# Moving the convolution's first transforms into the expert rounds, and the first half's additions and routing into attention rows 21 to 26

## The chip, the cores and the metric

The kernel runs on one core of a Trainium2 chip. Five engines work beside each other, each through its own list of instructions in order: TensorE (PE, matrix products), VectorE (DVE), ScalarE (ACT), GpSimd (POOL) and SyncE (SP, which here issues DMA transfers). They wait for each other on semaphores alone. The metric is the device time of one execution in microseconds (us).

## What is computed

Two transformer-like layers on x of shape (4, 1024, 128), all in float32:

```python
xn = layernorm(x)
x = x + causal_attention(xn) + top1_experts(xn)   # 8 experts of one matrix, capacity T/8, T = 4096
xn = layernorm(x)
u, v = xn @ Wu + bu, xn @ Wv + bv
h = filter_mlp(position_table) * exp(-0.01 * t)    # 1024 x 128
conv = irfft(rfft(v, 2048) * rfft(h, 2048))[:1024]
x = x + (u * conv) @ Wo + bo
p, i = top_k(softmax(xn @ Wg), 2)                  # 2 of 8 experts for each token
x = x + sum over k of p_k * (relu(xn @ W1[i_k] + b1[i_k]) @ W2[i_k] + b2[i_k])
```

The Fourier transforms are a radix-16 step over the 16 blocks of 128 positions, made by additions on VectorE, and then products with 128 by 128 matrices on TensorE, one set for each of 8 classes of frequencies (`KS`).

## The kernel before

The 4096 tokens are 32 tiles of 128. The program has three parts.

**Attention rows.** A loop over `n` from 0 to 31 runs on PE, ACT and DVE alike, one row of 128 queries in each step. In row `n` DVE takes the maximum of the scores of row `n + 1` (`row_max`), so PE's scores and ACT's exponentials are a row ahead; whatever DVE does before `row_max` holds up the next row. Tables of row numbers put the other work into this loop. From row 21 on DVE adds the first layer's experts to the finished tiles (`add_tiles`, with the statistics for the second layer norm): `ADD_BEFORE_MAX` names the rows where that stands before the maximum, `ADD_BEHIND_ROW` those where it stands behind the row. POOL turns the statistics of 8 tiles into the reciprocal deviation (`inverse_std`) and a bias; ACT normalises the tiles (`norm_rows`, table `NORM_AT`, line 1000); PE transposes them and multiplies them with the gate weights (`transpose_norms`, `gates`, rows `GATES_AT`); and DVE does the routing of the first half of the tokens (tiles 0 to 15) in 30 small steps (`routing1(0)`), placed by `ROUTING_BEFORE_MAX` and `ROUTING_BEHIND_ROW`. Step 12 gives the one-hot matrix, whose counts PE makes in row `COUNTS_AT`; the steps behind it wait for an exponential on ACT in that row (`second_exp`).

**Prelude.** When the routing has its slots, POOL sends the 16 tiles of the first half to their experts in DRAM, each twice (two experts a token): 32 indirect DMAs (`dispatch`, line 816; `slots<-row,slot`). SP waits for all of them (`wait_sent1(0)`) before it loads the first sorted rows (`xs<-slots`). Beside that PE computes v and u (16 units `vu`), the tokens and gates of the last 8 tiles (`t`, `g`), the counts of the second half's routing (`rc`) and the first half's 8 forward transforms (`fw`, 4 products of 256 columns each). DVE does the last normalisation, the 22 additions of the radix step (`radix_passes`), the second half's routing, and the 8 complex products with the filter's spectrum (`product`).

**Rounds.** 40 rounds of two tiles of sorted rows each (`PAIRS1`). In round `r` PE does the second product of the experts (`expert_out(r)`, psO), then a part of the convolution as `conv_at(r)` tells, then the first product of round `r + 1` (`expert_hidden`, psT) and the transposes of round `r + 2` (`expert_rows`, line 1397). ACT makes the relu (line 1100), for which the next `expert_out` waits. DVE writes the result (`ys`), POOL sends it back to DRAM (`send_back`, line 839), and between two of those also dispatches two tiles of the second half (`SCATTER_PIECES`) after `SCATTER_IN_PRELUDE` of them ahead of the rounds. The convolution has two halves (batches 0 and 1, 2 and 3): before, round 0 to 3 hold the inverse transforms of the first half, 4 to 7 the forward ones of the second, 8 to 11 its inverse ones (`FORWARD_AT`, `INVERSE_AT`), two a round; the output projections follow from round 14 and 21 (`BACK_AT`). One set of 8 matrices in SBUF (`mats`) is reloaded by SP from the forward to the inverse form and back, among the row loads.

## Time and profile before

| | us |
|---|---|
| Median of 3 runs (lowest, highest) | 494.16 (493.19, 494.60) |
| Profiled execution: its own time | 496.47 |
| Profiled execution: span from first to last instruction | 494.7 |

| engine | busy us | share of the span |
|---|---|---|
| PE | 374.0 | 76% |
| DVE | 289.3 | 58% |
| POOL | 238.8 | 48% |
| ACT | 226.4 | 46% |

The mean clock granted to TensorE was 0.914 of full speed. The busy shares are means over parts with different limits, and a busy PE is no PE at its peak. To learn what a change in one place is worth, one reads the chain of waits there (who ended last), then the timelines of the engines at that place, then windows of whole rounds.

### The profile page before, as it was taken

Reading aid. Unit: us, or ns where it says so; the run is one execution under the profiler, and the core shown is the slowest. Engines: PE = TensorE matmul, PEld = TensorE weight load, DVE = VectorE, ACT = ScalarE, POOL = GpSimd, SP = SyncE. Lnnn points to the kernel's source line nnn. Section 1 sums busy time; section 2 is a strip of 40 time slices with the busy share of each in tenths; the row PEclk is TensorE's granted clock in tenths of the full one; section 3 lists DMA queues with packets and bytes.
Section 4 is the critical chain, followed back from the end, with each engine's and each line's share of the span. In section 5 each row is a group of like instructions: output and inputs, shape, how many; then the busy total and the mean of one; then the engine's idle time right before and its main releaser. Section 6 shows DMA issues by size and latency. Waiting matters only on the chain.

```text
span 494.7 us, 7803 instructions
## 1 busy us (share of the span) xinstructions
PE 374.0 (76%) x2302; PEld 306.5 (62%) x2302; DVE 289.3 (58%) x786; ACT 226.4 (46%) x551; POOL 238.8 (48%) x246
## 2 busy tenths in 40 slices
PE   0778688989997966959997978888887778766620
PEld 0652256678775535737996867777776667756620
DVE  4955535753774697375688884478438772244105
ACT  1452143225334317335343065434557676687824
POOL 2502666212666423006666676666666455355640
PEclk9995768989999897797998989999999999999985
DMA  9999999537221250001111382444322215422407
GB/s 215 260 228 311 149 153 156 73 90 253 83 83 39 68 135 1 1 0 44 34 33 38 72 255 70 146 142 136 109 81 74 64 24 155 143 66 75 126 15 250
DMA packets 64745, 55.05 MB, mean 111 GB/s; under 512 B 6820, under 2 KB 56684, under 8 KB 64447
## 3 DMA queue, kind: packets, MB, share of 16 engines
q1 hardware_dynamic: 57888, 41.71, 36.5%
q0 software_dynamic: 6656, 12.51, 8.8%
q10 hardware_dynamic: 158, 0.33, 0.4%
q8 instruction: 19, 0.31, 0.3%
q14 instruction: 24, 0.19, 0.1%
HBM read 30.44 MB, written 25.27 MB: 113 GB/s over the span
## 4 chain that ended last, share of the span: by engine, by line
PE 50%; DVE 12%; ACT 12%; issue 11%; DMA 9%; POOL 3%; SPq 2%; ACTq 0%; POOLq 0%; DVEq 0%
PE psS L1139 20%; PE psO L1139 16%; PE psT L1139 10%; ACT hT L1100 7%; DMA slots<-row,slot 3%; POOL slots L816 2%; PE psT L1242 2%; DMA moe<-ys,xs 2%; DVE work L1698 2%; SPq L691 2%; ACT row L1000 1%; DMA moe<-ys,ring 1%; DMA work<-in_wvg 1%; DVE xres L1732 1%; DVE work L1681 1%
## 5 line engine op out<-in xcount | busy, mean ns | idle before, releaser
L816 POOL DMA_INDIRECT slots<-row,slot x64 | 70.9, 1108 | 57.2 <-DVE slot L1561 22.6
L839 POOL DMA_INDIRECT moe<-ys,xs x61 | 61.5, 1008 | 66.1 <-DVE ys L1724 19.1
L1139 PE MATMUL psO<-ring,hT 128*128 128x128 f32 x320 | 46.1, 288 | 45.0 <-ACT hT L1100 45.0
L1139 PEld LDWEIGHTS psO<-ring,hT 128*128 128x128 f32 x320 | 39.5, 194 | 53.2 <-issue 53.2
L1100 ACT ACTIVATE hT<-psT,ring 128x128 f32<-128x128 f32 x160 | 45.7, 368 | 45.5 <-PE psT L1139 45.4
L1862 DVE TENSOR_TENSOR ys<-psO,ring 128x256 f32<-128x256 f32 x40 | 17.0, 424 | 77.2 <-PE psO L1139 77.1
L1028 ACT ACTIVATE ring<-w 128x642 f32 x80 | 55.8, 762 | 1.0 <-issue 0.7
L829 POOL DMA_INDIRECT slots<-row,slot x32 | 32.1, 1004 | 45.1 <-DVE slot L1527 20.4
L993 ACT ACTIVATE work<-psT 128x512 f32<-128x512 f32 (+3 forms) x32 | 16.5, 516 | 72.0 <-PE psT L1242 72.0
L839 POOL DMA_INDIRECT moe<-ys,w x35 | 37.3, 1065 | 23.0 <-DVE ys L1862 9.1
L1139 PE MATMUL psT<-xsT,ring 128*128 128x128 f32 x320 | 42.3, 275 | 0.5 <-ACT xsT L1093 0.5
L1139 PE MATMUL psS<-work 128*128 128x512 f32 (+3 forms) x96 | 39.2, 520 | 4.4 <-DVE work L1691 3.0
L1139 PE MATMUL psO<-work 128*128 128x128 f32 x288 | 41.6, 296 | 0.0
L1139 PEld LDWEIGHTS psT<-xsT,ring 128*128 128x128 f32 x320 | 39.9, 192 | 1.3 <-ACT xsT L1093 0.7
L983 ACT ACTIVATE work<-psS,work 128x128 f32<-128x128 f32 (+7 forms) x32 | 23.7, 740 | 35.6 <-DVE work L1702 35.5
L1242 PE MATMUL psT<-cst,work 128*128 128x128 f32 x144 | 24.8, 304 | 19.0 <-ACT work L983 18.5
L1139 PEld LDWEIGHTS psO<-work 128*128 128x128 f32 x288 | 39.0, 212 | 0.0
L1242 PEld LDWEIGHTS psT<-cst,work 128*128 128x128 f32 x144 | 17.3, 154 | 30.3 <-ACT work L983 22.4
L1139 PE MATMUL psS<-xT,work 128*128 128x512 f32 x64 | 34.6, 691 | 0.8 <-ACT work L983 0.8
L1698 DVE TENSOR_REDUCE work<-psS 128x1 f32<-128x128 f32 (+7 forms) x32 | 23.9, 748 | 13.7 <-PE psS L1139 13.7
L1139 PE MATMUL psS<-work,mats 128*128 128x256 f32 x128 | 30.0, 393 | 0.0
L1139 PE MATMUL psS<-xT,mats 128*128 128x256 f32 x128 | 29.0, 379 | 0.0
(273 smaller groups left out, 757.1 us busy)
## 6 DMA issues: line engine op xcount, KB each, us to landing
slots<-xs SPq DMA_DIRECT2D x14, 516.0 KB, 18.2
mats<-in_iv SPq DMA_DIRECT2D x16, 256.0 KB, 4.0
xs<-slots SPq DMA_DIRECT2D x61, 64.5 KB, 1.9
w<-in_w SPq DMA_DIRECT2D x8, 321.0 KB
w<-slots SPq DMA_DIRECT2D x35, 64.5 KB, 1.9
xres<-in_x SPq DMA_DIRECT2D x4, 512.0 KB, 9.5
moe<-xs SPq DMA_DIRECT2D x4, 512.0 KB, 11.3
mats<-in_fw SPq DMA_DIRECT2D x1, 2048.0 KB, 10.5
```

The lines of the kernel that those rows point to most:

```text
L691: sp.dma_start(xres[:, J * g:J * (g + 1), :], xv[g]).then_inc(x_loaded[g], 16)
L816: pool.indirect_dma_start(slots1[:, :], bass.IndirectOffsetOnAxis(ap=(slot1, slot2)[k][:, i:i + 1], axis=0), row[:, i, :], None, bounds_ch ...
L829: pool.indirect_dma_start(dst[:, :], bass.IndirectOffsetOnAxis(ap=slots[:, i:i + 1], axis=0), row[:, i, :], None, bounds_check=bound, oob_ ...
L839: pool.indirect_dma_start(dst[:, :], bass.IndirectOffsetOnAxis(ap=row_slots[l][m][:, D:ROWW].bitcast(I32), axis=0), ys[:, n % UNROLL, :], ...
L983: act.activation(prob[n % 2][:, 0:(i + 1) * P], S[n % 2][:, :, :].rearrange("p a m -> p (a m)")[:, 0:(i + 1) * P], ACT.Exp, bias=negmax[:, ...
L993: act.activation(pT[n % 2][:, 0:k, :].rearrange("p j q -> p (j q)"), t_bank("p", n, 0)[:, 0:k * P], ACT.Copy).then_inc(pt_act, 1)
L1028: act.activation(pair_w[p % RING_PAIRS][:, t, :], w12[:, bass.ds(e, 1), :].rearrange("p e h -> p (e h)"), ACT.Copy).then_inc(e_w, 1)
L1100: last = act.activation(hT[:, k, :], TP[1][:, k * P:(k + 1) * P], ACT.Relu, bias=pair_w[p % RING_PAIRS][:, k // 2, B1_AT + k % 2:B1_AT + k ...
L1139: return pe.matmul(o, lhsT, rhs, start=start, stop=stop)
L1242: last = pe.transpose(t_bank("p", n, c)[:, (j - 4 * c) * P:(j - 4 * c + 1) * P], prob[n % 2][:, j * P:(j + 1) * P], ident)
L1698: dve.tensor_reduce(negmax[:, n:n + 1], S[n % 2][:, :, :].rearrange("p a m -> p (a m)")[:, 0:(n % J + 1) * P], X, ALU.max, negate=True).th ...
L1862: tt(ys[:, m:m + 2, :], O[p % 2][:, 0:2 * D].rearrange("p (t d) -> p t d", d=D), pair_w[p % RING_PAIRS][:, :, B2_AT:W_COLS], ALU.add).then ...
```

## The change

Three things move; no arithmetic is added or removed.

- **The convolution.** The 8 forward transforms of the first half and their 8 products leave the prelude for rounds 0 to 3. Every later stage moves back by four rounds or five: inverse transforms of the first half to rounds 4 to 7, the second half's forward ones to 8 to 11, its inverse ones to 12 to 15, the projections to 18 and 26. DVE's additions are dealt out anew (`RADIX_AT`); in the prelude 10 of the first 22 stand before the second half's routing, 4 in its middle and 8 behind it (before: 10 and 12). The matrices are reloaded from row load 15 on, three sets of 8 in a row.
- **The first half's additions and routing.** Tiles 0 to 7 are added behind row 21, tiles 8 to 15 in row 22 ahead of the maximum, tiles 16 to 23 only behind row 26 and in row 27. Tiles 0 to 15 are normalised and transposed one row earlier; the routing's 30 steps stand behind rows 24 (12) and 25 (10) and ahead of the maximum of row 26 (8); before, they lay in rows 26 to 28.
- **POOL.** The norm of tiles 16 to 23 is computed behind the sixth dispatch, the last two groups of four behind the tenth and the eighteenth (before: ahead of the dispatches, behind the fourth and the twelfth). Of the second half's 32 dispatches 6 stand ahead of the rounds (before: 12).

```diff
-GATES_AT = (24, 25, 29)
-NORM_AT = {23: [(0, 0), (0, 1)], 24: [(1, 0), (1, 1)], 27: [(2, 0)], 28: [(2, 1)]}
-COUNTS_AT = 27
+TOKENS_AT = (23, 24, 29)
+GATES_AT = (23, 24, 29)
+NORM_AT = {22: [(0, 0), (0, 1)], 23: [(1, 0), (1, 1)], 28: [(2, 0), (2, 1)]}
+COUNTS_AT = 25
-ADD_BEFORE_MAX = {22: (4, 8), 23: (12, 16), 25: (20, 24), 29: (24, 28), 31: (28, 30)}
-ADD_BEHIND_ROW = {21: (0, 4), 22: (8, 12), 24: (16, 20)}
-ROUTING_BEFORE_MAX = {26: 6, 28: 8}
-ROUTING_BEHIND_ROW = {26: 6, 27: 10, 28: R1_STEPS}
+ADD_BEFORE_MAX = {22: (8, 16), 27: (20, 24), 29: (24, 28), 31: (28, 30)}
+ADD_BEHIND_ROW = {21: (0, 8), 26: (16, 20)}
+ROUTING_BEFORE_MAX = {26: R1_STEPS}
+ROUTING_BEHIND_ROW = {24: 12, 25: 10}
-FORWARD_AT, INVERSE_AT, BACK_AT = (None, 4), (0, 8), (14, 21)
-RADIX_FIRST = 10
-RADIX_AT = {0: 6, 1: 6, 2: 5, 3: 5, 4: 1, 5: 1, 6: 1, 7: 1}
-RADIX_AT.update({r: 5 if r in (8, 9, 10, 14, 15, 16) else 4 for r in range(8, 21)})
+FORWARD_AT, INVERSE_AT, BACK_AT = (0, 8), (4, 12), (18, 26)
+RADIX_IN_ROUTING = (10, 4)
+RADIX_AT = {**{r: 2 for r in range(4)}, 4: 4, 5: 4, 6: 3, 7: 3, **{r: 2 for r in range(8, 12)}, **{r: 4 for r in range(12, 25)}, 17: 3, 25: 3}
-SCATTER_IN_PRELUDE, SCATTER_PIECES = 12, 2
-NORM_IN_SCATTER = (4, 12)
-FIRST_INV_MATS = {3: (0, 1), 5: (2, 3), 14: (4, 5, 6, 7)}
-INV_MATS_AFTER, FW_MATS_AFTER = 24, 16
+SCATTER_IN_PRELUDE, SCATTER_PIECES = 6, 2
+NORM_IN_SCATTER = (6, 10, 18)
+MATS_FROM = RING[1]
...
-            for g in range(B - 1):
+            def second_norm(g):
...
+            second_norm(0)
+            second_norm(1)
...
+            def norms_in_scatter(j):
+                if j == NORM_IN_SCATTER[0]:
+                    second_norm(2)
+                if j in NORM_IN_SCATTER[1:]:
+                    inverse_std(2 * B - 1, J // 2 * (NORM_IN_SCATTER.index(j) - 1), J // 2)
...
-            take(passes, RAD_F - RADIX_FIRST)
+            take(passes, RADIX_IN_ROUTING[1])
             finish(second_routing)
+            take(passes, RAD_F - sum(RADIX_IN_ROUTING))
             dve.wait_ge(hspec_done, 4)
-            for c in range(NC):
-                product(c)
```

POOL's list from its first dispatch to the second half's (`veps`, `rstd` are the norms; `128x8` a group of 8 tiles, `128x4` of 4; `COPY row<-cst` changes the token numbers for the second expert). Before:

```order
L816 DMA slots<-row,slot 10240x129 x4
L801 TENSOR_SCALAR veps<-mv 128x4
L803 TENSOR_TENSOR rstd<-veps,cst 128x4
L816 DMA slots<-row,slot 10240x129 x8
L801 TENSOR_SCALAR veps<-mv 128x4
L803 TENSOR_TENSOR rstd<-veps,cst 128x4
L816 DMA slots<-row,slot 10240x129 x4
L825 COPY row<-cst 128x8 x2
L816 DMA slots<-row,slot 10240x129 x28
```

The same stretch of POOL after the change:

```order
L815 DMA slots<-row,slot 10240x129 x6
L800 TENSOR_SCALAR veps<-mv 128x8
L802 TENSOR_TENSOR rstd<-veps,cst 128x8
L863 TENSOR_TENSOR veps<-mv,rstd 128x8
L865 TENSOR_SCALAR veps<-veps 128x8
L815 DMA slots<-row,slot 10240x129 x4
L800 TENSOR_SCALAR veps<-mv 128x4
L802 TENSOR_TENSOR rstd<-veps,cst 128x4
L815 DMA slots<-row,slot 10240x129 x6
L824 COPY row<-cst 128x8 x2
L815 DMA slots<-row,slot 10240x129 x2
L800 TENSOR_SCALAR veps<-mv 128x4
```

A norm of 8 tiles has come in among the dispatches, and the last norm of 4 tiles now stands behind 18 of them (its second instruction and 20 more dispatches follow).

PE's list where the prelude ends and the rounds begin (`psS<-work,mats` are transforms of the convolution, `psT<-cst,xs` the transposes of sorted rows, `psO<-ring,hT` is `expert_out`). Before:

```order
L1139 MATMUL psS<-wu,xT 128x128
L1139 MATMUL psS<-work,mats 128x256 x32
L1397 MATMUL psT<-cst,xs 128x128 x2
L1139 MATMUL psT<-xsT,ring 128x128 x4
L1397 MATMUL psT<-cst,xs 128x128 x2
L1139 MATMUL psO<-ring,hT 128x128 x4
L1139 MATMUL psS<-work,mats 128x256 x8
```

After the change:

```order
L1150 MATMUL psS<-wu,xT 128x128
L1410 MATMUL psT<-cst,xs 128x128 x2
L1150 MATMUL psT<-xsT,ring 128x128 x4
L1410 MATMUL psT<-cst,xs 128x128 x2
L1150 MATMUL psO<-ring,hT 128x128 x4
L1150 MATMUL psS<-work,mats 128x256 x8
L1150 MATMUL psT<-xsT,ring 128x128 x4
```

The 32 products of the forward transforms are gone from between the last u unit and the first sorted rows; the 8 products behind `expert_out` are inverse transforms before and forward ones after.

DVE's list behind row 24 and in row 25 after the change (`L1711` to `L1785` are a row's maximum and reciprocal, `L1729` its result; the others the routing's steps):

```order
L1553 SCALAR_TENSOR_TENSOR tables<-tables,cst 128x128
L1554 TENSOR_REDUCE best<-tables 128x16
L1555 TENSOR_TENSOR tables<-tables,best 128x128
L1556 TENSOR_TENSOR ohb<-tables 128x128
L1711 TENSOR_REDUCE work<-psS 128x1
L1715 TENSOR_SCALAR work<-work 128x1
L1785 RECIPROCAL work<-work 128x1
L1729 SCALAR_TENSOR_TENSOR xres<-psO,work,xres 128x128
L1514 TENSOR_REDUCE best<-tables 128x16
L1515 RECIPROCAL gate<-best 128x16
```

Before, this row held no routing:

```order
L1732 SCALAR_TENSOR_TENSOR xres<-ring,gate,xres 128x128 x4
L1736 BN_STATS stats<-xres 128x6 x4
L1740 BN_AGGR mv<-stats 128x2 x4
L1698 TENSOR_REDUCE work<-psS 128x1
L1702 TENSOR_SCALAR work<-work 128x1
L1772 RECIPROCAL work<-work 128x1
L1716 SCALAR_TENSOR_TENSOR xres<-psO,work,xres 128x128
L1494 TENSOR_REDUCE m<-lg 128x16
```

Four additions stood ahead of row 25's maximum (of row 26's scores), and the first routing step behind it; now the twelfth step stands ahead of that maximum and the thirteenth behind.

## Rows read from the trace of the kernel before

**Rows 1.** Chain that ended last, 277 to 283; columns: start us, us, what.

```profile
277.77 2.28 DMA slots<-row,slot
...
280.52 2.42 DMA xs<-slots
...
282.98 0.34 PE psT L1397
```

**Rows 2.** Timeline of TensorE; start us, us, line, operation, count, [idle before, releaser].

```profile
239.76 0.22 PE L1139 MATMUL psS<-biasb,pickb 96*128 96x128 bf16 x1
...
265.80 0.23 PE L1139 MATMUL psS<-biasb,pickb 96*128 96x128 bf16 x1 [3.13 <-DVE tables L1511]
...
268.02 14.76 PE L1139 MATMUL psS<-work,mats 128*128 128x256 f32 x64
...
286.75 2.04 PE L1139 MATMUL psO<-ring,hT 128*128 128x128 f32 x8 [1.59 <-ACT hT L1100]
```

**Rows 3.** Rounds 0, 5 and 12 by window; columns as headed.

```profile
core 0: us, PE busy (x) PEld busy (x) DVE busy (x) ACT busy (x) POOL busy (x), PEclk, DMA share, GB/s
286.75:295.16 8.41, 7.30 (x35) 6.49 (x35) 7.67 (x14) 3.87 (x11) 6.25 (x5) 0.80 0.96 281
...
322.36:329.16 6.80, 5.69 (x34) 5.08 (x35) 5.12 (x11) 2.67 (x9) 4.34 (x5) 1.00 0.51 147
...
369.97:373.32 3.35, 2.24 (x19) 2.04 (x19) 1.73 (x4) 2.67 (x9) 1.94 (x2) 1.00 0.27 77
```

**Rows 4.** Timeline of GpSimd, 182 to 278.

```profile
182.35 0.23 POOL L801 TENSOR_SCALAR veps<-mv 128x8 f32<-128x8 f32 x1 [13.27 <-DVE mv L1740]
...
184.93 0.25 POOL L865 TENSOR_SCALAR veps<-veps 128x8 f32<-128x8 f32 x1
...
221.51 1.12 POOL L816 DMA_INDIRECT slots<-row,slot  x1 [22.63 <-DVE slot L1561]
...
241.80 0.23 POOL L801 TENSOR_SCALAR veps<-mv 128x4 f32<-128x4 f32 x1 [1.66 <-DVE mv L1740]
...
277.77 0.97 POOL L816 DMA_INDIRECT slots<-row,slot  x1 [0.30 <-issue]
```

**Rows 5.** Timeline of VectorE, additions and routing, 174 to 221.

```profile
174.29 1.14 DVE L1732 SCALAR_TENSOR_TENSOR xres<-work,gate,xres 128x128 f32<-128x128 f32 x4 [1.24 <-DMA work<-moe]
...
179.98 1.13 DVE L1732 SCALAR_TENSOR_TENSOR xres<-work,gate,xres 128x128 f32<-128x128 f32 x4
...
182.10 1.19 DVE L1698 TENSOR_REDUCE work<-psS 128x1 f32<-128x1024 f32 x1
...
206.79 0.37 DVE L1494 TENSOR_REDUCE m<-lg 128x16 f32<-128x128 f32 x1 [3.71 <-ACT lg L1009]
...
211.68 0.29 DVE L1543 TENSOR_TENSOR ohb<-tables 128x128 bf16<-128x128 f32 x1
...
215.55 0.37 DVE L1501 TENSOR_REDUCE best<-tables 128x16 f32<-128x128 f32 x1 [2.34 <-ACT em L1018]
...
220.44 0.17 DVE L1561 CAST slot<-m 128x16 int32<-128x16 f32 x1
```

**Rows 6.** Timeline of ScalarE, attention rows 23 and 24.

```profile
183.51 1.11 ACT L983 ACTIVATE work<-psS,work 128x1024 f32<-128x1024 f32 x1 [2.67 <-DVE work L1702]
...
192.89 3.18 ACT L1000 ACTIVATE row<-xres,veps,rstd 128x128 f32<-128x128 f32 x8
...
195.97 1.06 ACT L1005 ACTIVATE xT<-psT 128x512 f32<-128x512 f32 x2
```

**Rows 7.** Timeline of TensorE, attention rows 24 and 25.

```profile
189.53 1.95 PE L1139 MATMUL psO<-work 128*128 128x128 f32 x16
...
204.32 2.12 PE L1139 MATMUL psO<-wg,xT 128*128 128x8 f32 x16
```

**Rows 8.** Timeline of GpSimd in the rounds: first and eleventh pair sent back.

```profile
301.86 0.97 POOL L839 DMA_INDIRECT moe<-ys,xs  x1 [1.26 <-issue]
...
367.41 0.97 POOL L839 DMA_INDIRECT moe<-ys,xs  x1 [0.78 <-DMA slots<-row,slot]
```

More of the change, by code:

```diff
@@ L239, in conv_at @@
         vu = [("vu", k) for k in range(len(VU_ORDER))]
-        return (vu[:5] + [("t", 2 * B - 2), ("t", 2 * B - 1)] + vu[5:8] + [("g", B - 1)] + vu[8:12] + [("rc", 2)] + vu[12:]
-                + [("fw", c) for c in range(NC)])
-    if FORWARD_AT[1] <= r < FORWARD_AT[1] + NC // 2:
-        return [("fw", NC + 2 * (r - FORWARD_AT[1]) + u) for u in range(2)]
+        return (vu[:4] + [("t", 2 * B - 2), ("t", 2 * B - 1)] + vu[4:7] + [("g", B - 1)] + vu[7:11] + [("rc", 2)] + vu[11:])
+    for h in range(HALF):
+        at = FORWARD_AT[h]
+        if at <= r < at + NC // 2:
+            return [("fw", NC * h + 2 * (r - at) + u) for u in range(2)]
     for h in range(HALF):
@@ L532, in two_layer_kernel @@
         for n in range(NT):
+            if n in TOKENS_AT:
+                T_USES += [("t", 2 * TOKENS_AT.index(n) + u) for u in range(2)]
             T_USES += [("p", n, c) for c in range((n % J + 4) // 4)]
@@ L756, in _ @@
                 load_rows(1, slots1, n)
-                if n in FIRST_INV_MATS:
-                    for c in FIRST_INV_MATS[n]:
-                        inverse_mats(0, c)
-                if 0 <= n - INV_MATS_AFTER < NC:
-                    inverse_mats(1, n - INV_MATS_AFTER)
-                if 0 <= n - FW_MATS_AFTER < NC:
-                    sp.wait_ge(b_full, n - FW_MATS_AFTER + 1)
-                    load_mats(n - FW_MATS_AFTER, fw_in)
+                k, c = divmod(n - MATS_FROM, NC)
+                if k in (0, 2):
+                    inverse_mats(k // 2, c)
+                if k == 1:
+                    sp.wait_ge(b_full, c + 1)
+                    load_mats(c, fw_in)
                 b = n - BACK_A_AFTER
@@ L870, in _ @@
             pool.wait_ge(slot1_ready, 2)
+            def norms_in_scatter(j):
[3 more added lines that the diff above has]
+                    inverse_std(2 * B - 1, J // 2 * (NORM_IN_SCATTER.index(j) - 1), J // 2)
             for i in range(HT):
[L872 to L873 removed]
+                norms_in_scatter(i)
                 dispatch(0, 0, i)
@@ L878, in _ @@
             for i in range(HT):
+                norms_in_scatter(HT + i)
                 dispatch(0, 1, i)
@@ L1032, in _ @@
             for n in range(NT):
+                if n in TOKENS_AT:
+                    g = TOKENS_AT.index(n)
+                    for u in (2 * g, 2 * g + 1):
+                        take_transposed(u, t_bank("t", u))
                 take_pt(n)
@@ L1053, in _ @@
                     g = GATES_AT.index(n)
-                    for u in (2 * g, 2 * g + 1):
-                        take_transposed(u, t_bank("t", u))
                     take_gates(g, o_bank("g", g))
@@ L1307, in _ @@
                     filter_layer(FILT_AT.index(n))
+                if n in TOKENS_AT:
+                    g = TOKENS_AT.index(n)
+                    for u in (2 * g, 2 * g + 1):
+                        wait_emptied(pe, T_USES, T_AT[("t", u)])
+                        transpose_norms(u, t_bank("t", u))
                 transpose_probs(n)
@@ L1323, in _ @@
                     g = GATES_AT.index(n)
-                    for u in (2 * g, 2 * g + 1):
-                        wait_emptied(pe, T_USES, T_AT[("t", u)])
-                        transpose_norms(u, t_bank("t", u))
                     wait_emptied(pe, O_USES, O_AT[("g", g)])
@@ L1821, in radix_back @@
                 dve.wait_ge(b_free, NC * (hf + 1))
+                after(n_rad[0])
                 yield from radix_inverse(spec[hf], vv[hf])
@@ L1866, in _ @@
             second_routing = routing1(1, c_bank("rc", 2))
-            take(passes, RADIX_FIRST)
+            take(passes, RADIX_IN_ROUTING[0])
             take(second_routing, R1_OH)
-            take(passes, RAD_F - RADIX_FIRST)
+            take(passes, RADIX_IN_ROUTING[1])
             finish(second_routing)
+            take(passes, RAD_F - sum(RADIX_IN_ROUTING))
             dve.wait_ge(hspec_done, 4)
-            for c in range(NC):
-                product(c)
             for r in range(PAIRS1):
```

3 lines of the change are left out of this document (removed).

## The prediction, made before the changed kernel had run

> **What bounds the kernel now.** I read the chain of waits first. From round 0 to the last round it lies on TensorE; ahead of round 0 it does not. The first half's last dispatch is issued by GpSimd at 277.77, its rows land 2.28 us later, SyncE loads the sorted rows (2.42 us), and TensorE transposes them at 282.98 [rows 1]. So 32 dispatches on GpSimd, which began at 221.51 when the routing gave out its slots [rows 4], set the start of the rounds.
>
> TensorE's timeline shows what lies beside them: the u and v units from 239.76, a wait of 3.13 us for the second half's routing, and the first half's 8 forward transforms from 268.02 to 282.8 [rows 2]. These 14.8 us end when the rows arrive. The two paths are level: the transforms cost nothing where they stand, and the prelude can only shorten if both get shorter. The change does that, and pays for it in the rounds.
>
> Then the rounds, by window [rows 3]. Round 12, without convolution, takes 3.35 us; round 5, with two transforms, 6.80; round 0 takes 8.41 at a granted clock of 0.80. TensorE's idle time in a round is the same with and without transforms (3.35 - 2.24 = 1.11 and 6.80 - 5.69 = 1.11): it waits for the relu behind `expert_hidden`, and the transforms stand ahead of that. They hide in no wait; each pair costs 6.80 - 3.35 = 3.45 us wherever its round is.
>
> **The change, part by part.**
>
> *The transforms.* Before, 12 rounds hold two (0 to 11), now 16 (0 to 15). Four more rounds at 3.45 us: **+13.8 us**. Products, inverse transforms and projections keep their number.
>
> *What hides the rest in the rounds.* VectorE's 8 products leave the prelude. Round 5 has two products and one radix step, 5.12 of 6.80 us busy [rows 3]; rounds 0 to 3 get two steps, at 1.2 us the longest, so VectorE is near full in round 0 and drops behind by about 1 us, which psO's two banks and the lighter rounds behind it take up: nothing. GpSimd in the rounds with two dispatches takes (367.41 - 301.86) / 10 = 6.55 us for a round [rows 8], just inside 6.80; with 6 instead of 12 dispatches ahead of the rounds, 13 rounds hold two (10 before), all among the 16 long ones: nothing. SyncE's matrix reloads wait for row loads that follow results sent back four rounds earlier; each set has about four rounds of 6.8 us before it is used: nothing. If that cover failed, a late set would cost its load time once, a few us.
>
> *The start of the dispatches.* Only the routing's end counts. The first additions wait for their DMA until 174.29 in both kernels [rows 5]. Four tiles take 182.10 - 179.98 = 2.12 us, the rotation between them 3.6 (179.98 - 174.29 - 2.12), so tiles 0 to 15 are done at 174.29 + 4 x 2.12 + 3.6 = 186.3. The maximum of row 23 (1.19, with its scaling 1.3) ends at 187.6. Now ScalarE sets the pace: the exponential of row 23 (1.11, with its sum 1.3) to 188.9, 8 tiles normalised in 3.18 [rows 6] to 192.1, two copies of transposes (1.06) and the row's own copy and the next exponential (about 1.0) to 194.2, the other 8 tiles to 197.4, then a short copy and again two copies and row 24's own to about 199.8. TensorE has row 23's weighted sum (1.95) ahead of the gates (2.12) [rows 7]: gates out at 203.3, copied at 203.6. Before, the routing began at 206.79: it gains 3.1 us.
>
> Twelve steps took 4.0 us before without the row between them (206.79 to 211.97, less 1.1) [rows 5]: to 207.6. The maximum and result of the row between take 1.1, and the exponential that step 13 needs comes behind row 26's on ScalarE, some 0.8 later: 209.5. From there to both slots it took 215.55 to 220.61 = 5.06 us with nothing between: 214.6. The first dispatch followed the slots after 0.9 us: **215.5 instead of 221.51, 6.0 us earlier**. It is uncertain by some 2 us either way, since the pieces between 187.6 and 203.3 are put together by hand from single rows.
>
> *Their length.* From the first to the last dispatch it takes 56.26 us now [rows 4]. The wait of 1.66 us for the last tiles' statistics goes, since that norm now stands behind 18 dispatches, at about 250. The norm of 8 tiles comes in: 182.35 to 185.18 = 2.83, with its gap 3.0. So 57.6 us: last dispatch at 273.1, rows transposed at 273.1 + 5.21 = 278.3 against 282.98: **-4.6 us**.
>
> *What is late next.* Tiles 16 to 23 get their norm only behind the sixth dispatch, at about 228, where ScalarE already waits in row 28; that moves the last rows and the end of the attention by some 5 us, to about 245. Then TensorE waits inside the prelude for the last four tiles. Their norm begins behind 18 dispatches (56.26 / 32 = 1.76 us each, all stalls in) and the norm of 8: 215.5 + 31.6 + 3.0 = 250. Before, it began at 241.80 [rows 4] and the units ended at 268.0 [rows 2], 26.2 later; so they now end near 276, or 273 without the wait of 3.13. The second half's routing, on which GpSimd's next dispatches hang, shifts alike. All of this ends before 278.3, so it costs nothing as long as GpSimd is last; the margin is 2 to 5 us. The added wait of ScalarE holds the row copies behind it, and through them TensorE and VectorE: this is the 5 us just named.
>
> **Sum.** Span 494.7 + 13.8 - 4.6 = 503.9 us; with 1.77 outside the span, 505.7 against 496.47 for the profiled execution. That execution lies 2.3 above the median of the runs, so in medians 494.16 + 9.2 = **503.4 us**.
>
> **Rivals.**
>
> *Cold start.* TensorE would idle for 2 to 5 us ahead of 278.3, and only short bursts follow. The row on this is round 0: 8.41 against 6.80 us at a granted clock of 0.80 [rows 3], after the 1.59 us wait of [rows 2], and it was fully busy before. If round 0 runs wholly at the lower of the two levels (1.2 GHz), its 5.69 us of products become 11.4, and with 1.11 idle it takes 12.5, 4.1 more than before: about 507.5. The Trainium skill, "TensorE: Matmul & The Clock Gate", section "HAM oscillation", says that the gate halves the clock when TensorE is kept waiting between bursts, which speaks against emptying the prelude; by it alone this rival, not the forecast, would be the result. The 0.80 of round 0 agrees in kind; no row shows how a longer wait counts.
>
> *The prelude's own chain is last.* If the units end 3 us or more later than I figure, the units end behind the rows, and every further microsecond adds one: 505 to 508.
>
> *The routing is quicker.* If ScalarE's row copies and TensorE's weighted sum do not delay the gates, the bound is the statistics at 186.3, their norm 2.8, 3.2 of normalising, 1.1 of copies, 2.1 of gates, 0.3: 195.8; with the steps (4.0 + 5.06 + 0.9 + a row's 1.1) dispatches begin at 206.9, and the time is 494.8. Halfway, at 211, it is 499. I take the late end because the engines work their lists in order and the rows above show those pieces in them.
>
> *Faster.* The same mechanism with GpSimd's stretch unprolonged: a first dispatch at t gives 13.8 + 1.4 - (221.5 - t); the sign turns at t = 206.3, and more than 0.3% is gained from 204.8 on (492.6 or less), if the units also end by 268. It needs round 0 without its slow start as well, for which speaks that 8 matrix loads leave rounds 0 and 1 (DMA share 0.96 in round 0). Such a run would come out near 492.
>
> *It doesn't do what it says.* If the dispatches are ready earlier but the last normalisation holds the prelude to its old end at 283, nothing is gained there: 494.2 + 13.8 = 508.
>
> **Chances.** About 0.3% (1.5 us) is what a measurement of this kernel can tell from no change. Forecast, 500 to 506: 0.62. Cold start or the prelude's chain, 505 to 508: 0.15. Quicker routing, 496 to 500: 0.12. Within 0.3%: 0.05. Faster: 0.06. So slower 0.89, same 0.05, faster 0.06. The range leaves out the two last and the lower part of the quick routing: 497.5 to 508.
>
> **What would show it.** In the profile after: rounds 0 to 15 near 6.8 us each, round 16 near 3.35; the first dispatch of the first half near 215.5; the first sorted rows transposed near 278; an idle TensorE of some 2 to 5 us ahead of them; ScalarE waiting for GpSimd's norm in row 28. Wrong would be: rounds 0 to 3 clearly shorter than 6.8 us, or a first dispatch near 207.

## The result and the profile after

| | before | after |
|---|---|---|
| Median, us (lowest, highest), 10 runs each | 494.69 (490.57, 496.55) | 509.11 (507.72, 510.34) |
| Ratio after / before (95% interval) | | 1.0295 (1.0267 to 1.0322) |
| Profiled execution: its own time | 496.47 | 509.40 |
| Profiled execution: span | 494.7 | 507.6 |
| Busy PE, DVE, POOL, ACT | 374.0, 289.3, 238.8, 226.4 | 378.4, 289.9, 238.9, 226.0 |
| Mean granted clock of TensorE | 0.914 | 0.903 |

The changed kernel is 2.9% slower. Slower was right, the size was not: 503.4 was predicted and 508.0 was the end of the range. Ratios, here and below, use only the runs within 1.5% of a kernel's fastest; where these are few (5 of 17 of the kernel before, beside e7 and e8), a ratio can point another way than the medians.

The end of the prelude in the chain of waits (start, us, what), where [rows 1] stood before:

```profile
271.89 0.35 POOL slots L815
272.24 4.11 issue
276.35 2.37 DMA slots<-row,slot
...
279.18 2.46 DMA xs<-slots
...
281.68 0.49 PE psT L1410
```

The last dispatch still sets the start of the rounds. But the rows are transposed at 281.68, only 1.3 us earlier than at 282.98 (the chain runs through the second of the two tiles; the first came 0.9 us earlier), and a piece of 4.11 us stands where GpSimd issues the last but one dispatch. GpSimd's timeline, for [rows 4] (start, us, line, operation, count, idle before and releaser):

```profile
216.79 1.11 POOL L815 DMA_INDIRECT slots<-row,slot  x1 [27.98 <-DVE slot L1574]
...
225.41 0.23 POOL L800 TENSOR_SCALAR veps<-mv 128x8 f32<-128x8 f32 x1 [0.15 <-issue]
...
249.16 0.23 POOL L800 TENSOR_SCALAR veps<-mv 128x4 f32<-128x4 f32 x1 [0.15 <-issue]
...
270.14 0.97 POOL L815 DMA_INDIRECT slots<-row,slot  x1 [0.31 <-issue]
271.89 4.16 POOL L815 DMA_INDIRECT slots<-row,slot  x1 [0.78 <-DMA slots<-row,slot]
276.35 1.06 POOL L815 DMA_INDIRECT slots<-row,slot  x1 [0.30 <-issue]
```

The first dispatch is 4.7 us earlier than in [rows 4]; the norms stand behind 6 and 18 dispatches as planned. Most dispatches take about 1 us, three of the others 1.45 to 2.00, and one takes 4.16. VectorE beside it:

```profile
271.38 0.41 DVE L665 SCALAR_TENSOR_TENSOR work<-work 128x256 f32<-128x256 f32 x1
...
274.52 0.67 DVE L682 SCALAR_TENSOR_TENSOR work<-work 128x512 f32<-128x512 f32 x1
275.33 1.23 DVE L631 TENSOR_TENSOR work<-work 128x1024 f32<-128x1024 f32 x1
```

From 271.38 to 275.19 VectorE runs the 8 additions that the change puts behind the second half's routing, without a pause. The held dispatch ends at 276.05, 0.86 us after the last of them, as if its 0.97 us of work had begun only then.

TensorE around it, for [rows 2], and ScalarE's wait for GpSimd:

```profile
246.00 0.22 PE L1150 MATMUL psS<-biasb,pickb 96*128 96x128 bf16 x1
...
280.76 0.47 PE L1410 MATMUL psT<-cst,xs 128*128 128x128 f32 x1 [10.51 <-DMA xs<-slots]
```

```profile
228.12 3.18 ACT L1009 ACTIVATE row<-xres,veps,rstd 128x128 f32<-128x128 f32 x8 [1.78 <-POOL veps L865]
```

The units begin at 246.00 instead of 239.76, and TensorE then waits 10.51 us for the rows. ScalarE waits in row 28 for the norm. The windows of the stretch from the first rows to round 0, of round 0, of round 5 and of round 16, for [rows 3] (columns as there, the granted clock third from the end):

```profile
280.76:286.02 5.26, 3.45 (x12) 2.48 (x13) 0.00 (x0) 3.05 (x9) 3.14 (x4) 0.50 0.83 177
286.02:294.62 8.60, 7.50 (x34) 6.62 (x35) 4.01 (x8) 2.67 (x9) 4.61 (x5) 0.78 0.37 100
321.82:328.62 6.80, 5.70 (x35) 5.08 (x35) 1.43 (x4) 3.86 (x11) 4.29 (x7) 1.00 0.54 153
396.60:399.95 3.35, 2.24 (x19) 2.03 (x19) 2.08 (x4) 2.67 (x9) 0.82 (x1) 1.00 0.08 20
```

The rounds are as predicted (6.80 with transforms, 3.35 without), but TensorE comes out of the prelude at half its clock, 1.2 GHz (0.50), and round 0 takes 8.60 us.

### The profile page after: what moved, and what is told of

Same layout as the page of the kernel before. It is cut to its first block, busy times and chain, and to the rows that moved or that the text cites. A ratio compares the mean times of both kernels' runs of the same rounds, so it can differ in the third digit from the quotient of the medians.

```text
span 507.6 us, 7802 instructions
## 1 busy us (share of the span) xinstructions
PE 378.4 (75%) x2302; PEld 307.7 (61%) x2302; DVE 289.9 (57%) x786; ACT 226.0 (45%) x551; POOL 238.9 (47%) x246
## 4 chain that ended last, share of the span: by engine, by line
PE 30%; ACT 7%; issue 6%; DMA 4%; POOL 2%; DVE 1%; ACTq 0%; POOLq 0%; SPq 0%; DVEq 0%
PE psS L1150 13%; PE psO L1150 9%; PE psT L1150 7%; ACT hT L1111 7%; DMA slots<-row,slot 2%; POOL slots L815 1%; DMA xT<-moe 1%; PE psS L1389 1%; DVE xres L1907 1%; DVE xres L1911 1%; DMA xs<-slots 0%; DMA moe<-ys,xs 0%; ACT xT L1142 0%; POOL moe L838 0%; PE psT L1410 0%
## 5 line engine op out<-in xcount | busy, mean ns | idle before, releaser
L815 POOL DMA_INDIRECT slots<-row,slot x64 | 69.3, 1082 | 63.4 <-DVE slot L1574 28.0
L838 POOL DMA_INDIRECT moe<-ys,xs x61 | 63.0, 1033 | 70.6 <-DVE ys L1876 30.5
L828 POOL DMA_INDIRECT slots<-row,slot x32 | 32.5, 1015 | 44.2 <-DVE slot L1540 20.2
L1150 PE MATMUL psS<-work 128*128 128x512 f32 (+3 forms) x96 | 41.4, 543 | 6.4 <-DVE work L1704 5.0
L1150 PE MATMUL psO<-work 128*128 128x128 f32 x288 | 43.5, 305 | 0.0
L1150 PEld LDWEIGHTS psT<-xsT,ring 128*128 128x128 f32 x320 | 41.0, 196 | 1.6 <-ACT xsT L1104 0.8
L1150 PEld LDWEIGHTS psO<-work 128*128 128x128 f32 x288 | 40.9, 221 | 0.0
L1253 PE MATMUL psT<-cst,work 128*128 128x128 f32 x144 | 26.1, 316 | 14.3 <-ACT work L992 13.2
L1253 PEld LDWEIGHTS psT<-cst,work 128*128 128x128 f32 x144 | 18.4, 161 | 25.7 <-ACT work L992 16.7
L1150 PEld LDWEIGHTS psS<-work 128*128 128x128 f32 x96 | 17.7, 210 | 20.0 <-DVE work L1704 9.3
L1729 DVE SCALAR_TENSOR_TENSOR xres<-psO,work,xres 128x128 f32<-128x128 f32 x32 | 11.0, 344 | 32.3 <-PE psO L1150 32.2
```

The lines of the kernel that those rows point to most:

```text
L815: pool.indirect_dma_start(slots1[:, :], bass.IndirectOffsetOnAxis(ap=(slot1, slot2)[k][:, i:i + 1], axis=0), row[:, i, :], None, bounds_ch ...
L828: pool.indirect_dma_start(dst[:, :], bass.IndirectOffsetOnAxis(ap=slots[:, i:i + 1], axis=0), row[:, i, :], None, bounds_check=bound, oob_ ...
L838: pool.indirect_dma_start(dst[:, :], bass.IndirectOffsetOnAxis(ap=row_slots[l][m][:, D:ROWW].bitcast(I32), axis=0), ys[:, n % UNROLL, :], ...
L1150: return pe.matmul(o, lhsT, rhs, start=start, stop=stop)
L1253: last = pe.transpose(t_bank("p", n, c)[:, (j - 4 * c) * P:(j - 4 * c + 1) * P], prob[n % 2][:, j * P:(j + 1) * P], ident)
L1729: stt(xres[:, n, :], o_bank("o", n)[:, 0:D], rrec[:, n:n + 1], xres[:, n, :], ALU.mult, ALU.add).then_inc(o_done, 1)
```

## Experiments

The part before about 168 us is the same in all these kernels, yet executions differ there by up to 10 us, so the times of the traces below are counted from GpSimd's last send-back of the first layer (167.50 in the profile before, 167.23 after; at 165.7 to 167.6 in ten profiles, with a granted clock of 0.67 to 0.68 from 40 to 60 us, and at 157.3 to 162.0 in the other eight, with 0.76). Medians carry that spread, so single runs are read by the trace. Dispatch columns give starts, "out 0" is the first `expert_out`, "rest" the span from there.

| run | first dispatch | last dispatch | out 0 | round 0 us | rest | sum |
|---|---|---|---|---|---|---|
| before | 54.01 | 110.27 | 119.25 | 8.41 | 207.95 | 327.2 |
| after | 49.56 | 109.12 | 118.79 | 8.60 | 221.58 | 340.4 |
| e1_rows_alone | 48.16 | 107.99 | 128.50 | 6.80 | 206.3 | 334.8 |
| e2_convolution_alone | 53.87 | 111.90 | 121.71 | 8.81 | 221.8 | 343.6 |
| e3_vector_held | 49.55 | 105.93 | 115.55 | 8.50 | 221.5 | 337.1 |
| e4_filled, e9_filled_again | 48.17, 49.23 | 106.48, 108.68 | 118.34, 118.43 | 6.79, 8.48 | 219.7, 221.5 | 338.1, 340.0 |
| e5_one_input | 48.15 | 106.43 | 116.03 | 8.44 | 221.4 | 337.5 |
| e6_behind12 | 49.60 | 110.55 | 120.13 | 9.63 | 222.6 | 342.8 |
| e7_held_and_filled | 49.53 | 105.93 | 115.37 | 8.47 | 221.5 | 336.9 |
| e10, e13 (gaps filled) | 48.23, 49.32 | 107.01, 105.62 | 116.92, 114.71 | 6.80, 6.80 | 219.8, 219.9 | 336.8, 334.6 |
| e8_split | 54.00 | 107.88 | 117.81 | 6.80 | 206.3 | 324.2 |
| e12_split_and_classes | 53.94 | 107.82 | 116.71 | 9.65 | 209.0 | 325.7 |
| e14, e16 (split, gaps filled) | 53.97, 54.88 | 107.85, 109.88 | 116.77, 119.86 | 6.80, 6.80 | 206.4, 206.3 | 323.1, 326.1 |
| e11_half_forward | 49.52 | 108.83 | 118.58 | 6.98 | 214.8 | 333.4 |
| e15_changed_gaps_filled | 49.41 | 108.87 | 119.46 | 6.73 | 219.8 | 339.2 |

**One part of the change alone.** Theory 1 was the prediction's: GpSimd's dispatches and TensorE's units and transforms are level, so only both parts together make the prelude shorter.

The additions, the routing and the norms as changed, the convolution as before:

```diff
-FORWARD_AT, INVERSE_AT, BACK_AT = (0, 8), (4, 12), (18, 26)
+FORWARD_AT, INVERSE_AT, BACK_AT = (None, 4), (0, 8), (14, 21)
-SCATTER_IN_PRELUDE, SCATTER_PIECES = 6, 2
+SCATTER_IN_PRELUDE, SCATTER_PIECES = 12, 2
...
```

> Only the first part of the change is made: the additions, the norms and the routing of the first half in rows 21 to 26, with GpSimd's norms among its dispatches; the convolution stays as before, its first transforms in the prelude. Theory 1 (the prelude has two level paths, so shortening one gains nothing): the attention ends some 6 us later, the units end near 270, the transforms follow and end near 285, so the rounds begin 2 to 3 us later than before and the time is 2 to 3 us longer than before. Rival (GpSimd's dispatches alone set the start of the rounds): they begin 3 to 5 us earlier and the time is 3 to 5 us shorter than before.

Measured: median 497.7 us, ratio 1.0085 (1.0031 to 1.0140). TensorE's timeline:

```profile
242.12 0.22 PE L1153 MATMUL psS<-biasb,pickb 96*128 96x128 bf16 x1
...
268.16 0.29 PE L1153 MATMUL psS<-biasb,pickb 96*128 96x128 bf16 x1 [3.13 <-DVE tables L1527]
...
270.69 15.59 PE L1153 MATMUL psS<-work,mats 128*128 128x256 f32 x64
286.12 0.38 PE L1413 MATMUL psT<-cst,xs 128*128 128x128 f32 x2
```

The last dispatch came 2.3 us earlier than before (table), but the transforms ended only at 286.3, and the rows waited for them, not the other way round. Counted as in the table, out 0 is 9.25 us late, 8.6 of it since the units begin at 80.9 (242.12) instead of 72.3. Theory 1 holds; the loss is larger than expected. About 2.1 of the 8.6 came with this execution: the units begin at 78.8 in the changed kernel, but at 80.9 in e1, e4, e5 and e10, whose granted clock from 200 to 240 us was 0.66 to 0.71 instead of 0.79 to 0.83.

The convolution as changed, everything else as before:

```diff
-FORWARD_AT, INVERSE_AT, BACK_AT = (None, 4), (0, 8), (14, 21)
+FORWARD_AT, INVERSE_AT, BACK_AT = (0, 8), (4, 12), (18, 26)
-SCATTER_IN_PRELUDE, SCATTER_PIECES = 12, 2
+SCATTER_IN_PRELUDE, SCATTER_PIECES = 6, 2
...
```

> Only the second part is made: the first transforms leave the prelude for rounds 0 to 3 and the later stages move back; rows and norms stay as before. Theory 1: the four long rounds cost 13.8 us, the dispatches end where they did and the rounds begin at the same place or, after an idle TensorE, up to 1.5 us later: 14 to 16 us longer than before, so about as long as the full change. Rival (the rows in 21 to 26 are needed for the gain and give most of it back): 18 us or more, as the full change would then owe some 4 to 5 us to the earlier routing.

Measured: median 509.46 us, ratio 1.0347 (1.0273 to 1.0422); 16.4 us more in the trace. From out 0 on the execution is 13.9 us longer, the price of the four rounds and 0.4 in round 0. Theory 1 holds on this side too: TensorE, rid of the transforms, waited 19.83 us for the rows, and out 0 came no earlier. A dispatch took 4.57 us here too, again from the start of the 8 additions behind the routing:

```profile
263.92 4.57 POOL L813 DMA_INDIRECT slots<-row,slot  x1 [0.89 <-DMA slots<-row,slot]
```

**The held dispatch.** Theory 2: VectorE's run of additions holds GpSimd's dispatch.

```diff
+            for s, n in zip(sent1, (HT // 2, HT // 2, HT)):
+                dve.wait_ge(s, 16 * n)
             take(passes, RAD_F - sum(RADIX_IN_ROUTING))
```

> The full change, but VectorE waits until all dispatches of the first half have landed before it does the 8 radix additions that now stand behind the second half's routing. Theory 2 (the one dispatch of 4.16 us at 271.89 is held up by VectorE's unbroken run of additions with two inputs from SBUF, 271.38 to 276.5): it falls back to about 1 us, the last dispatch leaves near 273, the rounds begin about 3 us earlier, and the time is about 3 us shorter than with the full change. Rival (a slow DMA or a chance of that run): no difference.

Measured: median 500.9 us, ratio 1.0222 (1.0163 to 1.0280). The same dispatch:

```profile
271.68 0.97 POOL L815 DMA_INDIRECT slots<-row,slot  x1 [0.78 <-DMA slots<-row,slot]
```

The stretch from the first to the last is 56.38 instead of 59.56, the sum is 3.3 us less. VectorE starts the additions 4.2 us later, at no price. Theory 2 holds. The long dispatch is no chance of one execution either: wherever the 8 additions stand behind the routing unheld and with two operands, one dispatch took 4.15 to 4.57 us (after, e2, e4, e9, e11, e15) and ended 0.85 to 0.86 us after the last of them.

More additions behind the routing, `RADIX_IN_ROUTING = (10, 0)`:

> The changed kernel with 12 instead of 8 of the first 22 additions behind the second half's routing (none in its middle). VectorE then runs two-operand additions without a break from about 269 to 276.5. Theory 2: the dispatch that is issued just after 269 is held until the additions end, about 6 us, and as one more dispatch follows it, the last one comes at 277 to 278 instead of 276.35 (about 1.3 us later). Rival (the long dispatch has nothing to do with VectorE): 4.16 us at the same dispatch as before, last dispatch at 276.4.

Measured: 511.75 us in one run. GpSimd, and the run of additions on VectorE beside it:

```profile
271.37 6.01 POOL L815 DMA_INDIRECT slots<-row,slot  x1 [0.78 <-DMA slots<-row,slot]
277.68 1.05 POOL L815 DMA_INDIRECT slots<-row,slot  x1 [0.30 <-issue]
```

```profile
270.29 0.67 DVE L655 SCALAR_TENSOR_TENSOR work<-work 128x512 f32<-128x512 f32 x1
...
275.85 0.67 DVE L682 SCALAR_TENSOR_TENSOR work<-work 128x512 f32<-128x512 f32 x1
```

The run ends at 276.52, the held dispatch at 277.38: 0.86 us later, as in the changed kernel. The stretch is 60.95, 1.4 us longer. In the kernel before, GpSimd has such a dispatch too, inside the 56.26 us of [rows 4] and unseen by the prediction; it ended 0.84 us after the additions in the middle of the routing (263.88):

```profile
262.20 2.52 POOL L816 DMA_INDIRECT slots<-row,slot  x1 [0.89 <-DMA slots<-row,slot]
```

But not every dispatch beside such a run is held to its end. One at 263.21 in the changed kernel took 1.47 us and ended before the run did, and in e1, where the same 12 additions as in e6 stand in the middle of the routing (260.00 to 266.23, without a pause), none was held:

```profile
260.75 1.37 POOL L818 DMA_INDIRECT slots<-row,slot  x1 [0.89 <-DMA slots<-row,slot]
```

The next two took 1.23 and 1.14 us. So an unbroken run of such additions isn't enough by itself; what decides isn't shown.

What in the additions does it? The last 8 with one operand, which leaves out what they compute:

```diff
+            if steps is rad and count[0] < RAD_F:
+                def stt(o, i, c, j, m, n):
+                    return eng.tensor_reduce(o, i.unsqueeze(len(i.shape)), X, ALU.add)
             after(s10)
             did(stt(uv_[:, 0, 0], ej_[:, 1, 1], -TAU, ej_[:, 0, 1], ALU.mult, ALU.add))
```

> The changed kernel with one edit: of the radix step's first 22 additions the last 8, which stand behind the second half's routing, read one operand in SBUF instead of two (a sum over one element in their place, so what they compute is left out). Theory 2a (two operands in SBUF hold a GpSimd dispatch): the dispatch of 4.16 us near 272 falls back to about 1 us, the last dispatch moves from 276.35 to about 273 and the rows come 3 us earlier. Rival 2b (any busy VectorE holds it, or the DMA queues do): the long dispatch stays at 3 to 4 us.

Measured: 497.51 us in one run. VectorE is as busy, and no dispatch waits for it:

```profile
264.14 3.75 DVE L666 TENSOR_REDUCE work<-work 128x256 f32<-128x256 f32 x8
```

```profile
241.13 0.23 POOL L803 TENSOR_SCALAR veps<-mv 128x4 f32<-128x4 f32 x1 [2.62 <-DVE mv L1756]
...
263.13 1.23 POOL L818 DMA_INDIRECT slots<-row,slot  x1 [0.78 <-DMA slots<-row,slot]
264.66 0.97 POOL L818 DMA_INDIRECT slots<-row,slot  x1 [0.30 <-issue]
```

The nearest comparison is e4 (below), whose execution ran alike up to there: with two operands, its dispatch at the same place, 0.52 us behind the start of the additions in both, took 4.16 us.

```profile
268.30 4.16 POOL L816 DMA_INDIRECT slots<-row,slot  x1 [0.30 <-issue]
```

So it is the second operand (or this form of instruction), not a busy VectorE: 2a holds for these 8 additions, as far as one profile can say; e1 shows that a second operand alone doesn't always do it. The last dispatch came 2.7 us earlier than in the changed kernel, but that isn't the hold alone: the first was 1.4 us earlier in this execution, and the norm behind the eighteenth then waited 2.62 us for its statistics. The Trainium skill, "SBUF — State Buffer", section "Who interferes with whom", says that a VectorE instruction with two inputs in SBUF contends with a GpSimd instruction that reads SBUF, which agrees with 4.16 against 0.97 us. The same section tells of a probe in which `tensor_tensor` did not stall a DMA, and infers a reason; here additions of the form `scalar_tensor_tensor` did in some places, and the measurement decides.

**The clock at the start of the rounds.** Theory 3: TensorE's idle time before the rows costs the clock behind them. 40 products that nobody reads fill it:

```diff
+                if r == PRELUDE:
+                    pe.wait_ge(o_done, NT)
+                    for _ in range(FILLERS):
+                        mm(O[1][:, 0:P], ident, wu[:, :])
                 if 0 <= r + 1 < PAIRS1:
                     expert_hidden(r + 1)
```

> The full change, with 40 products that nobody reads (128 columns, into a free bank) in TensorE's idle time behind the last unit, some 9 us. Theory 3 (the idle time lowers the granted clock, and the first round pays for it): the stretch from the first sorted rows to round 0 takes 3.4 us instead of 4.3 and round 0 takes 6.8 instead of 8.6, so the time is about 2.7 us shorter than with the full change. Rival (round 0 is slow for another reason, such as the loads beside it): round 0 stays at 8.4 or more and the time does not move.

Measured: median 507.29 us, ratio 1.0293 (1.0211 to 1.0374). Round 0 took 6.79 us, and theory 3 looked right: the products lasted up to the rows. The same kernel once more:

> The kernel of e4_filled once more, unchanged, to see whether its quick round 0 comes again. Theory 3 (TensorE's idle time ahead of the rounds costs the clock): round 0 takes 6.8 us at full clock again. Rival 3b (what round 0 loses does not hang on the idle time of the prelude; the kernel before and e7_held_and_filled, whose TensorE was busy up to the rows, lost 1.6 us in it as well): it may as well take 8.4 us at a granted clock of 0.80, while the stretch from the rows to the first result stays near 3.6 us.

Measured: 501.4 us in one run, but round 0 took 8.48. Here TensorE still waited 1.91 us between the last of the products and the rows, so this alone doesn't refute theory 3. The windows from the first rows to round 0 and of round 0:

```profile
272.95:277.98 5.03, 3.16 (x12) 2.40 (x13) 0.00 (x0) 3.05 (x9) 3.22 (x4) 0.67 0.81 189
277.98:286.46 8.48, 7.38 (x34) 6.54 (x35) 4.01 (x8) 2.67 (x9) 4.41 (x5) 0.80 0.20 57
```

Both mends, VectorE held and the fillers:

> The changed kernel with both mends: VectorE waits for the first half's dispatches to land before the last 8 additions, and TensorE is kept busy by 40 products whose result nobody reads. If theories 2 and 3 are separate terms, they add up: 3.3 and 2.3, so 5.6 us off the changed kernel, with the rows at the same distance from the first dispatch as in the run with VectorE held and round 0 at 6.8 us. It is then still about 7 to 8 us (1.5%) slower than the kernel before, because the four more long rounds cost 13.8 and the earlier start gives back 6 at most. Rival: the two mends are worth the same wait twice, then only 3.3 us.

Measured: median 506.01 us against 494.07, ratio 1.0374 (1.0303 to 1.0444), which tells no gain from none; in the trace 3.5 us less than the changed kernel, which is the hold alone. TensorE was busy without a gap until the first rows, and those ran at full clock (2.4 GHz), yet round 0 did not, as the windows show (the last is round 0):

```profile
270.00:274.00 4.00, 4.00 (x38) 4.00 (x37) 1.23 (x5) 1.99 (x3) 2.82 (x3) 1.00 0.16 52
274.00:278.00 4.00, 4.00 (x38) 4.00 (x38) 2.38 (x6) 0.00 (x0) 2.14 (x3) 1.00 0.36 85
280.00:282.56 2.56, 1.19 (x10) 0.98 (x10) 0.82 (x1) 2.56 (x8) 1.35 (x2) 1.00 0.73 177
282.56:291.03 8.47, 7.36 (x35) 6.42 (x35) 4.02 (x8) 2.67 (x9) 5.00 (x5) 0.80 0.37 111
```

That speaks against theory 3, as the kernel before does, whose TensorE was busy up to the rows and lost 1.6 us in round 0 as well [rows 3]. What both have is two short waits between the rows and round 0, for ScalarE's copy and its relu. Theory 3c: those decide. The kernel of e7 with 37 products ahead of the rows, and 2 and 6 more in these two waits:

```diff
+FILLERS, IN_GAPS = 37, {-2: 2, -1: 6}
...
                 if 0 <= r + 2 < PAIRS1:
                     expert_rows(r + 2)
+                for _ in range(IN_GAPS.get(r, 0)):
+                    mm(O[1][:, 0:P], ident, wu[:, :])
```

> e7_held_and_filled with 37 products whose result nobody reads instead of 40, and with 2 and 6 more of them in TensorE's two waits behind the first rows (0.47 and 1.38 us there). Theory 3c (the waits between the rows and round 0 are what lowers the clock in round 0): round 0 takes 6.8 us at full clock instead of 8.47 at 0.80. Rival 3b (the low spell comes whatever stands ahead of round 0): 8.4 us.

> The kernel of e10_gaps_filled once more, unchanged. Theory 3c (the two waits between the first rows and round 0 are what lowers the clock in round 0): round 0 takes 6.8 us at full clock again. Rival 3b (a low spell comes or not, whatever stands ahead of round 0; of the 13 profiles so far 4 had none): 8.4 us in most cases.

Measured: 500.56 and 497.76 us, a run each, round 0 at 6.80 in both. The same two windows of e10:

```profile
275.26:278.87 3.61, 3.55 (x30) 3.19 (x29) 1.24 (x2) 2.94 (x9) 2.23 (x3) 1.00 0.85 182
278.87:285.67 6.80, 5.70 (x34) 5.08 (x35) 4.01 (x8) 2.67 (x9) 3.63 (x5) 1.00 0.32 92
```

The changed kernel with these 8 products alone:

> The changed kernel with the 2 and 6 products in the two waits behind the first rows, and nothing else: TensorE still idles for 10.5 us ahead of the rows, and VectorE still holds a dispatch. Theory 3c: round 0 takes 6.8 to 7 us instead of 8.60; rival 3d (the long idle stretch counts as well): the products behind the rows run at the lower level and round 0 takes 8 us or more.

Measured: 502.33 us in one run; TensorE idles for 11.05 us before the rows (windows: ten microseconds of that wait, first rows to round 0, round 0):

```profile
265.00:275.00 10.00, 0.00 (x0) 0.00 (x0) 5.19 (x11) 1.33 (x2) 7.14 (x5) 0.57 0.18 40
275.08:280.75 5.67, 5.60 (x29) 5.30 (x29) 0.00 (x0) 3.82 (x10) 3.80 (x4) 0.57 0.78 194
280.75:287.48 6.73, 5.62 (x37) 5.00 (x35) 4.02 (x8) 1.91 (x7) 2.99 (x4) 1.00 0.23 65
```

The rows still run near the lower level (0.57), so the long wait does cost something there, and out 0 comes no earlier; but round 0 is quick. With those two waits filled, round 0 took 6.7 to 6.8 us in 5 of 5 profiles (e10, e13, e14, e15, e16), without in 3 of 13 (e1, e4, e8). 3c holds as far as counts can say. All three that were spared lie among the eight executions whose first layer ended early (157.3 to 162.0); there round 0 was quick in 3 of 5 without and 3 of 3 with the products, in the other ten in 0 of 8 without and 2 of 2 with them (e14, e16). Why the early ones were spared more often isn't known. The Trainium skill, "TensorE: Matmul & The Clock Gate", section "HAM oscillation", lets the clock halve when TensorE waits between bursts. e15's rows (0.57) agree with that after a long wait; e7's round 0 (0.80) shows it behind waits of only 0.47 and 1.38 us.

**The price of the transforms.** Two instead of four products in each transform of rounds 0 to 3:

```diff
+                for n in range(2):
+                    last = mm(o[n], mats[:, c, 2 * n, :], a[:, n, :])
```

> The changed kernel with two instead of four products in each of the 8 transforms of rounds 0 to 3 (half of their work is left out). The prediction's first term (transforms hide in no wait of a round): rounds 1 to 3 take 6.80 - 3.45 / 2 = 5.1 us instead of 6.80, and the four rounds together 6 to 7 us less. Rival (another engine is near its limit in these rounds: VectorE's 5.12 us of products and additions, GpSimd's 6.55 us of sends and dispatches): rounds of 6.0 to 6.6 us.

Measured: 501.45 us in one run. Rounds 1 and 2 by window:

```profile
291.24:296.31 5.07, 3.96 (x26) 3.55 (x27) 4.86 (x10) 2.67 (x9) 2.38 (x3) 1.00 0.46 143
296.31:301.38 5.07, 3.97 (x26) 3.55 (x27) 4.80 (x10) 2.67 (x9) 3.20 (x4) 1.00 0.47 141
```

5.07 us where 5.1 was expected; rounds 0 to 3 are 6.8 us shorter in all. The transforms hide in nothing.

**Shortening both paths of the kernel before.**

```diff
-NORM_IN_SCATTER = (4, 12)
+NORM_IN_SCATTER = (4, 13)
...
-            take(passes, RAD_F - RADIX_FIRST)
+            take(passes, 4)
+            take(second_routing, R1_CUM - R1_OH)
+            take(passes, RAD_F - RADIX_FIRST - 4)
```

> The kernel before with two small edits ahead of the rounds: the last norm of 4 tiles stands behind 13 dispatches instead of 12 (GpSimd waited 1.66 us for its statistics there), and VectorE reads the second half's counts 8 additions earlier, so that TensorE does not wait 3.13 us for that bank. Theory 1 (two level paths, GpSimd's dispatches and TensorE's transforms, both must get shorter): rows 1.5 us earlier, as GpSimd's path gains 1.6 and TensorE's 3; the time 1 to 2 us (0.3%) below the kernel before. Rival (only one of the paths counts): 3 us or 0.

Measured: median 491.20 us against 494.07; ratio 1.0058 (0.9984 to 1.0131), unclear: it rests on few runs and goes the other way than the medians. In the trace the last dispatch is 2.4 us earlier and out 0 1.4, as the transforms are last now:

```profile
255.61 15.77 PE L1139 MATMUL psS<-work,mats 128*128 128x256 f32 x64 [1.86 <-DVE work L681]
```

They wait for all 22 additions. With a wait for each class:

```diff
-                if u % NC == 0:
-                    pe.wait_ge(rad, RAD_F * (u // NC + 1))
+                pe.wait_ge(rad, RAD_F * (u // NC) + (8, 3, 11, 12, 19, 20, 21, 22)[u % NC])
```

> e8_split, and each of the first 8 transforms waits only for the additions that its class needs (8, 3, 11, 12, 19, 20, 21, 22 of them), not for all 22. In e8 TensorE waited 1.86 us for the last addition and was last by about 1 us (last dispatch at 265.13, so rows could have come at 270.3; the transforms ended at 271.2). Theory 1: GpSimd's dispatches are last again, rows 0.9 us earlier than in e8 and 2.4 earlier than in the kernel before, and the time 2 to 4 us (0.6%) below the kernel before. Rival (TensorE's path was the only one): 1.86 us earlier than e8.

Measured: median 491.14 us against 494.22, ratio 0.9996 (0.9958 to 1.0034), so the same. Out 0 is 2.5 us earlier than before, as expected, but round 0 took 9.65 in the profile and gave half of it back:

```profile
283.08:292.73 9.65, 8.54 (x35) 7.35 (x35) 8.99 (x17) 3.87 (x11) 6.41 (x7) 0.70 0.86 263
```

So with the two waits filled:

> e12_split_and_classes with 2 and 6 products whose result nobody reads in TensorE's two waits behind the first rows. In e12 the rows came 2.4 us earlier than in the kernel before, but round 0 took 9.65 us instead of 8.41, so little was left. Theory 3c: round 0 takes 6.8 us at full clock in every execution, 2.9 less than in the profile of e12 and 1.6 less than in that of the kernel before; the median is 2 to 3 us below that of e12 and 4 us (0.8%) below the kernel before. Rival 3b: round 0 stays at 8.4 to 9.7 us in most executions, and the median at that of e12.

Measured: median 489.61 us against 494.38, ratio 0.9937 (0.9888 to 0.9986): 0.6% faster than the kernel before, clear of no change though small; 4.1 us less in the trace (2.5 ahead of the rounds, 1.6 in round 0). The windows from the first rows to round 0 and of round 0:

```profile
280.16:284.33 4.17, 3.82 (x29) 3.28 (x29) 3.77 (x8) 2.95 (x9) 2.58 (x3) 1.00 0.92 261
284.33:291.13 6.80, 5.69 (x35) 5.08 (x35) 6.49 (x12) 3.86 (x10) 4.64 (x5) 1.00 0.89 243
```

> A second profile of e14_split_gaps_filled. Theory 3c: round 0 at 6.8 us again; rival 3b: 8.4 us or more in one of the two.

Measured: 494.31 us in one run, round 0 at 6.80 again. Out 0 was 3.1 us later than in e14, 2.0 of it in the dispatches and the rest in the landing of the rows, so of the 4.1 us only 1.1 are left in this profile. The attention rows were slower in it: the units began 2 us later, and the granted clock from 200 to 240 us was 0.74 instead of 0.86.

## Why the prediction was wrong

In the profiled executions the change cost 12.9 us (span), 9.2 were predicted; in medians 14.4.

- **Four more rounds, +13.8: right.** Rounds 0 to 15 take 6.80 (round 0 apart), round 16 3.35; from out 0 to the end 13.63 us more, 0.19 of it round 0. e11 shows that no other engine limits these rounds. VectorE, expected to be near full in round 0, was busy for 4.01 of 8.60 us.
- **First dispatch at 215.5: 1.3 us off (216.79).** Additions, first norm and first normalisation ended within 0.6 us of the figures. Left out was that TensorE makes the gates of tiles 0 to 7 before it transposes tiles 8 to 15: the last copies ended at 201.2 instead of 199.8 and everything behind shifted. TensorE's order, and ScalarE's last copies behind it:

```profile
196.94 2.16 PE L1150 MATMUL psO<-wg,xT 128*128 128x8 f32 x16
...
199.52 1.05 PE L1271 MATMUL psT<-cst,row 128*128 128x128 f32 x8
...
202.90 1.85 PE L1150 MATMUL psO<-wg,xT 128*128 128x8 f32 x16
```

```profile
200.17 1.08 ACT L1014 ACTIVATE xT<-psT 128x512 f32<-128x512 f32 x2 [0.76 <-PE psT L1271]
```

- **Stretch of 57.6: 1.9 us off (59.56), and this is the step that failed in kind, not only in size.** The prediction weighed VectorE's order by when its results are due, and GpSimd's stretch by its own norms; it put nothing, and gave no reason, for VectorE's additions beside GpSimd's dispatches. They held one dispatch for 4.16 instead of 0.97 us. Without the hold the stretch is 56.38 (e3), shorter than predicted, since the 56.26 of before held one of its own. With the 3.3 us that e3's trace gained, the median would have been near 505.8 and inside the range.
- **Rows at 278.3: 281.68.** That is the two errors, and 0.1 more between dispatch and rows. Of 4.6 us only 1.3 were left.
- **Attention 5 us later, units end at 273 to 276, margin 2 to 5 us: right in kind.** 6.2 us later; the units ended at 270.25, as the wait for the second routing was gone, so TensorE waited 10.5 us. It cost nothing by itself, as predicted: GpSimd was last.
- **The cold start, given 0.15 together with the prelude's chain: it came in part.** 4.34 instead of 3.77 us from the rows to out 0, and 8.60 instead of 8.41 for round 0: 0.8 of the 4.1 us. The prediction had named the 1.59 us wait ahead of round 0 of before, but counted that round's 8.41 us as given; 1.6 of them go with the two waits behind the rows (3c).
- **Minus 2.3 for the median: wrong for this kernel.** It was taken from the kernel before, whose executions spread over 6 us. The profile after lies only 0.3 us above its median, so 2.0 of the miss stand here, outside the change. That the ten runs of the changed kernel lie close together (507.7 to 510.3) need not be a trait of it: e3, the same kernel with one wait more, spread from 499.8 to 506.0.
- **A slip in the rival "faster".** It calls the stretch unprolonged and yet adds 1.4 for its length; without that its sign would turn at 207.7 instead of 206.3 and its gain begin at 206.2 instead of 204.8. The forecast doesn't rest on it.

Together 3.4 (start) + 0.8 (clock) - 0.4 (rest of the rounds) + 2.0 (median) = 5.8, against 509.1 - 503.4 = 5.7.
